# Feed-forward weights folded inside self-attention, loads spread over cross-attention, and new orders in self-attention and routing

## Chip, cores and metric

The kernel runs on one core of a Trainium2 chip. The metric is the device time of one execution in microseconds (us).

## What is computed

One perceiver layer over 128 batches of 32 tokens of width 256. Cut to what matters:

```python
x1 = x + cross_attention(layernorm(x), ctx)          # 257 keys per batch, 16 heads
a  = layernorm(x1)
# self-attention, per batch of 32 tokens, 8 heads
fid = dots(qq, kq) / (|qq| |kq|);  logit = 0.5 * fid * (1 + 0.1 sin(pi fid)) + 0.5 * q.k / sqrt(32)
v1 = layernorm(a + softmax(logit) @ v @ Wo) * g1 + beta1
qm = (v1 @ W1 + b1) @ Wm + bm                        # 8 "qubits" per token
qe = tanh(qm) * cos(qm * pi / 4)
ff = (qe @ Wqo + bqo) @ W2 + b2
x2 = x1 + layernorm(v1 + ff) * g2 + beta2
c  = layernorm(x2)
out = x2 + shared_expert(c) + sum over the top 8 of 16 experts(c), weighted by sigmoid gates
```

W1 (256x1024), Wm (1024x8), Wqo (8x1024) and W2 (1024x256) have nothing nonlinear between them in pairs, so the kernel multiplies them once: `w_m` = W1 Wm, `b_m` = b1 Wm + bm, and `w_ff` = Wqo W2 with its biases. These products are called the fold.

## The kernel before

Five blocks follow one another, each ended for all engines before the next begins.

**`phase_attend`**, cross-attention: 32 groups of 4 batches (`G` = 32) in a software pipeline, one group started per step; `scores` with running maxima on VectorE, `scores_t` again transposed for the exponentials, `weigh` with the values. The negated maxima of a group (`top_rows`, 12 KB) go back into the query tile by a DMA that `load_top` issues on SP's queue; `scores_t` (L254) waits for it. In step G-1 SP issues seven loads (`folds`, L183), in step G the 15 loads of the next block (`blocks_in`, L186). In step G+3 TensorE runs `fold` (L286, L289, L291) ahead of `weigh(i - 5, 2)` of that step; VectorE adds the biases in `fold_out`.

**`phase_blocks`**, self-attention: 16 pairs of groups (`N2` = 16), 256 tokens each. Step i of the loop on each engine works on pair i (`turn_an`, `attend`, `turn_a`, `keys`, `queries`, `values`), pair i-1 (`plain`, `to_qubits`, `norms`, `dots`, `spread_norms`), pair i-2 (softmax on VectorE and ScalarE), pair i-3 (`weigh`, `output`) and pair i-4 (`turn_v1`, `qubits`). The order is written out by hand on each engine; an engine waits in it, with nothing overtaking. `attend` has two halves; VectorE's `residual` (L1036) needs both. From there VectorE goes through statistics, the softmax sums of pair i-2, `normalise`, `inverse_norms` and `spread_out` (L1077), which releases `spread_norms` on TensorE (L819), then `turn_probs` and `residual2`, which releases `qubits`. The step's marker below is ScalarE's copy `an_t` (L931), the first of each step.

**`phase_qubits`**: tanh and cosine over all tokens. **`phase_route`**: 16 pairs again, three deep: `feed` with `w_ff`, layernorm, second layernorm (`outer`, `outer_statistics`, `deviation2` on GpSimd, `normalise_last` on ScalarE), `turn`, `gates`, `scores`, `selection` on GpSimd, `choose`, `keep`, `combine`. Beside it VectorE splits the first expert's weights in two parts (`convert`, three times). **`phase_experts`**: 17 experts over 8 tiles of 512 tokens, three products each.

The order on TensorE in a steady step of self-attention, from the loop at L881: `turn_an(i)`, `weigh(i-3,0)`, `plain(i-1,0)`, `to_qubits(i-1)`, `weigh(i-3,1)`, `plain(i-1,1)`, `attend(i,0)`, `attend(i,1)`, `weigh(i-3,2)`, `plain(i-1,2)`, `norms(i-1)`, `weigh(i-3,3)`, `dots(i-1,0)`, `plain(i-1,3)`, `dots(i-1,1)`, `output(i-3)`, `turn_v1(i-4)`, `turn_a(i)`, `spread_norms(i-1)`, `qubits(i-4)`, `keys(i)`, `queries(i)`, `values(i)`.

In routing VectorE's order is `low(i-3)`, `outer(i-1)`, `feed_out(i)`, `choose(i-2)`, `outer_statistics(i-1)`, `centre(i)`, `combine(i-2)`; GpSimd's is `deviation1(i)`, `selection(i-2)`, `deviation2(i-1)`, `keep(i-2)`.

## Time and profile before

| | us |
|---|---|
| median of 3 timed runs | 2126.86 (2125.63 to 2138.16) |
| profiled execution | 2141.01 |
| its span, first to last instruction | 2139.2 |
| granted TensorE clock, mean over the span | 0.931 |

```profile
PE 1957.9 (92%) x15662; PEld 1519.7 (71%) x15712; DVE 1288.2 (60%) x3127; ACT 786.3 (37%) x1382; POOL 333.0 (16%) x617
## 2 busy tenths in 40 slices
PE   4899999889999985657999999999999999999998
PEclk9999999979989885557999999999999999999999
```

PE is TensorE, PEld its weight loads, DVE VectorE, ACT ScalarE, POOL GpSimd, SP the engine that only issues DMAs. The first line is busy time and share of the span. The two others cut the span into 40 slices of 53.5 us: tenths of busy time, and tenths of the full TensorE clock granted. Cross-attention is the first eight or so slices, self-attention the next seven, routing three, the experts the rest.

### The profile page before, as it was taken

What the parts mean: (1) busy time and instruction counts of PE and PEld (TensorE: products, weight loads), DVE (VectorE), ACT (ScalarE), POOL (GpSimd) and SP (SyncE); (2) the same over time, 40 slices, a digit from 0 to 9 for tenths busy, and PEclk for the clock granted to TensorE, in tenths of its full rate; (3) what the DMA queues carried; (4) which work ended last, traced back from release to release, by engine and by line L of the source; (5) the groups of instructions that cost most, each with busy time, mean ns of one, the idle gap of its engine ahead of it and who ended that gap; (6) DMA issues with size and microseconds to landing.
All of it is one profiled execution on the core that took longest, in us unless ns stands there. A gap on an engine that the chain in (4) does not pass through costs nothing.

```text
span 2139.2 us, 40727 instructions
## 1 busy us (share of the span) xinstructions
PE 1957.9 (92%) x15662; PEld 1519.7 (71%) x15712; DVE 1288.2 (60%) x3127; ACT 786.3 (37%) x1382; POOL 333.0 (16%) x617
## 2 busy tenths in 40 slices
PE   4899999889999985657999999999999999999998
PEld 2444444357777763436888888888888888888887
DVE  4787877526777765664555555555555555555554
ACT  2666666615555442222222222222222222222222
POOL 4555555111221212330000000000000000000000
PEclk9999999979989885557999999999999999999999
DMA  5444453310101001100000000000000000000002
GB/s 167 132 143 141 136 147 110 122 41 22 32 23 31 27 8 59 30 21 15 15 16 15 15 1 15 16 16 7 9 16 16 16 1 15 15 16 1 1 11 69
DMA packets 67951, 91.53 MB, mean 43 GB/s; under 512 B 10288, under 2 KB 43696, under 8 KB 67504
## 3 DMA queue, kind: packets, MB, share of 16 engines
q1 hardware_dynamic: 46256, 51.04, 8.1%
q10 hardware_dynamic: 21504, 37.88, 5.7%
q8 instruction: 127, 2.08, 0.4%
q14 instruction: 64, 0.52, 0.1%
HBM read 73.78 MB, written 14.73 MB: 41 GB/s over the span
## 4 chain that ended last, share of the span: by engine, by line
PE 54%; issue 0%; DVE 0%; DVEq 0%
PE y_ps L1615 18%; PE gate_ps L1600 18%; PE up_ps L1600 18%; DVE q_all L1682 0%; DVEq L1573 0%
## 5 line engine op out<-in xcount | busy, mean ns | idle before, releaser
L1640 ACT ACTIVATE silu<-gate_ps 128x512 f32<-128x512 f32 x272 | 162.7, 598 | 844.4 <-PE gate_ps L1600 844.4
L1666 DVE TENSOR_TENSOR h<-up_ps,silu 128x512 f32<-128x512 f32 x272 | 188.2, 692 | 452.9 <-PE up_ps L1600 452.9
L1615 PE MATMUL y_ps<-w_hi,h_hi 128*128 128x256 f32 x1088 | 307.6, 283 | 1.6 <-issue 1.6
L1615 PE MATMUL y_ps<-w_lo,h_hi 128*128 128x256 f32 x1088 | 307.4, 283 | 0.0
L1615 PE MATMUL y_ps<-w_hi,h_lo 128*128 128x256 f32 x1088 | 307.4, 282 | 0.0
L1682 DVE SCALAR_TENSOR_TENSOR q_all<-y_ps,comb_all,q_all 128x256 f32<-128x256 f32 x544 | 238.0, 479 | 72.9 <-PE y_ps L1615 72.1
L510 DVE TENSOR_REDUCE top<-s_ps 128x1 f32<-128x257 f32 x512 | 196.3, 415 | 81.1 <-PE s_ps L245 80.7
L1615 PEld LDWEIGHTS y_ps<-w_hi,h_hi 128*128 128x128 f32 x1088 | 207.7, 191 | 7.7 <-issue 1.8
L1615 PEld LDWEIGHTS y_ps<-w_lo,h_hi 128*128 128x128 f32 x1088 | 207.4, 191 | 6.7
L1615 PEld LDWEIGHTS y_ps<-w_hi,h_lo 128*128 128x128 f32 x1088 | 208.1, 191 | 0.0
L1673 DVE TENSOR_TENSOR h_lo<-h,h_hi 128x512 fp32r<-128x512 f32 x272 | 185.4, 681 | 0.0
L379 ACT ACTIVATE probs<-t_ps 128x512 f32<-128x512 f32 x256 | 152.9, 601 | 84.4 <-PE t_ps L254 56.2
L1600 PE MATMUL gate_ps<-c_hi,w_hi 128*128 128x512 f32 x544 | 170.4, 394 | 3.8 <-PEq L54 3.8
L1600 PE MATMUL gate_ps<-c_hi,w_lo 128*128 128x512 f32 x544 | 172.0, 398 | 0.0
L1600 PE MATMUL up_ps<-c_lo,w_hi 128*128 128x512 f32 x544 | 171.8, 397 | 0.0
L1600 PE MATMUL gate_ps<-c_lo,w_hi 128*128 128x512 f32 x544 | 171.6, 397 | 0.0
L1600 PE MATMUL up_ps<-c_hi,w_lo 128*128 128x512 f32 x544 | 171.4, 396 | 0.0
L1600 PE MATMUL up_ps<-c_hi,w_hi 128*128 128x512 f32 x544 | 169.6, 393 | 0.0
L1634 ACT CAST h_hi<-h 128x512 fp32r<-128x512 f32 x272 | 166.4, 612 | 1.0 <-DVE h L1666 1.0
L245 PE MATMUL s_ps<-k_stack,q_stack 128*128 128x257 bf16 x512 | 113.0, 281 | 22.2 <-DVE top L510 12.8
L245 PEld LDWEIGHTS s_ps<-k_stack,q_stack 128*128 128x128 bf16 x512 | 42.1, 99 | 127.2 <-DVE top L510 89.9
L1600 PEld LDWEIGHTS gate_ps<-c_lo,w_hi 128*128 128x128 f32 x544 | 103.1, 189 | 24.6
(216 smaller groups left out, 3126.7 us busy)
## 6 DMA issues: line engine op xcount, KB each, us to landing
ctx_sb<-in_ctx_t ACTq DMA_DIRECT2D x32, 1028.0 KB, 6.3
raw<-in_experts SPq DMA_DIRECT2D x17, 768.0 KB, 4.2
parts_scratch<-kv_parts SPq DMA_DIRECT2D x96, 64.5 KB
k_stack<-parts_scratch SPq DMA_DIRECT2D x64, 96.8 KB
x_sb<-in_x ACTq DMA_DIRECT2D x32, 128.0 KB, 2.2
x_c<-in_x SPq DMA_DIRECT2D x16, 256.0 KB, 2.9
x_scratch<-x_b SPq DMA_DIRECT2D x16, 256.0 KB, 2.1
x_f<-x_scratch SPq DMA_DIRECT2D x16, 256.0 KB, 2.7
```

The lines of the kernel that those rows point to most:

```text
L245: nc.tensor.matmul(s_ps[:, n % SB, 0:KEYS], q_stack[:, g % QR, b, 4 * blk:4 * blk + 4, :].rearrange("p h t -> p (h t)"), k_stack[:, g % KR ...
L379: nc.scalar.activation(probs[:, g % 2, b, c, :], t_ps[:, n % 2, :], ACT.Exp).then_inc(s["exp_out"], 1)
L510: nc.vector.tensor_reduce(top[:, b, blk:blk + 1], s_ps[:, n % SB, 0:KEYS], AX, ALU.max).then_inc(s["top_out"], 1)
L1600: mm = nc.tensor.matmul(ps[u % 2][:], wp[:, e % 2, which, k, inner], t[cp][:, k, span], start=(i == 0), stop=(i == len(terms) - 1))
L1615: mm = nc.tensor.matmul(y_ps[j % 2][:, c, :], hp[:, 2 * (j % 2) + half, P * c:P * (c + 1)], wp[:, e % 2, 2, half, :], start=(i == 0), stop ...
L1634: nc.scalar.copy(h_hi[:, u % 4], h[:, u % 2]).then_inc(s["hi_out"], 1)
L1640: nc.scalar.activation(silu[:, u % 2], gate_ps[u % 2][:], ACT.Silu).then_inc(s["silu_out"], 1)
L1666: nc.vector.tensor_tensor(h[:, u % 2], up_ps[u % 2][:], silu[:, u % 2], ALU.mult).then_inc(s["h_out"], 1)
L1673: nc.vector.tensor_tensor(h_lo[:, u % 4], h[:, u % 2], h_hi[:, u % 4].bitcast(F32), ALU.subtract).then_inc(s["lo_out"], 1)
L1682: nc.vector.scalar_tensor_tensor(t["y_all"][:, g, :], y_ps[j % 2][:, c, :], t["comb_all"][:, g, e:e + 1], t["y_all"][:, g, :], ALU.mult, A ...
```

## The change

Cross-attention no longer folds. All 22 small weight tensors are in `blocks_in`, and SP issues one of them per step from step 6 on. Self-attention folds: `fold_in` in step 0 and `fold_shift` in step 1, both ahead of `turn_a`, into the bank of `output`, with `fold_out` on VectorE in step 1; `fold_back` at the head of step N2+1, after the last logits, into the bank of `plain`, with `fold_back_out`. Only 32 of `w_ff`'s rows are written, and `wqo_t` is loaded 32 columns wide. `output(0)` waits for the first folds.

On TensorE in self-attention `norms(i-1)` stands between the halves of `attend(i)`; `turn_v1(i-4)` ahead of `dots`, `output(i-3)` between the two `dots`, and `plain(i-1,3)` between `keys` and `queries`. On VectorE `norms_out(i-1)` stands ahead of `residual(i)`.

In routing VectorE's order becomes `outer(i-1)`, `feed_out(i)`, `outer_statistics(i-1)`, `choose(i-2)`, `centre(i)`, `low(i-2)`, `combine(i-2)`; one conversion stays in step 0 and two go to step N2. GpSimd takes `selection(i-2)` first. TensorE and ScalarE take the feed of the next pair after the gates. The loop is one step shorter. `g1`, `beta1` and `g2` are loaded once instead of twice over.

Left out of the diff below: the removal of `fold` and `fold_out` from `phase_attend`, the same functions' instructions in `fold_out` and `fold_back_out` of `phase_blocks`, names of semaphores, and the index `[:, 0]` that falls away from `g1`, `beta1` and `g2`.

```diff
@@ -107,8 +107,8 @@
         inv_sum = sb("inv_sum", [P, XH])

-        folds = {n: sb(n + "_a", list(w[n].shape)) for n in ("w1_t", "wm", "b1", "bm", "wqo_t", "w2", "b2")}
-        FC = w["wm"].shape[1]
+        ahead = list(t["blocks_in"])
+        AHEAD = 6

...
@@ -178,13 +177,9 @@
                         store_parts(i)
                         load_keys(i)
-                    if i == G - 1:
-                        for n, dst in folds.items():
-                            sp.dma_start(dst[:], w[n]).then_inc(folds_in, 16)
-                    if i == G:
-                        for n, dst in t["blocks_in"].items():
-                            sp.dma_start(dst[:], w[n]).then_inc(blocks_in, 16)
-                sp.wait_ge(blocks_in, 16 * len(t["blocks_in"]))
+                    if 0 <= i - AHEAD < len(ahead):
+                        sp.dma_start(t["blocks_in"][ahead[i - AHEAD]][:], w[ahead[i - AHEAD]]).then_inc(blocks_in, 16)
+                sp.wait_ge(blocks_in, 16 * len(ahead))

...
@@ -328,8 +310,6 @@
                     if in_range(i - 4):
                         scores_last(i - 4)
-                    if i == G + 3:
-                        fold()
                     if in_range(i - 5):
...
@@ -584,8 +557,6 @@
                     if in_range(i):
                         values_out(i)
-                    if i == G + 4:
-                        fold_out()

...
@@ -733,6 +705,23 @@
             @block.tensor
             def _(pe):
+                def fold_in(k):
+                    for f in range(FC):
+                        mm = nc.tensor.matmul(u_qm_ps[:, NQ * k:NQ * (k + 1)], loads["w1_t"][:, f, P * k:P * (k + 1)], loads["wm"][:, f, :],
+                                              start=(f == 0), stop=(f == FC - 1))
+                    mm.then_inc(s["folded"], 1)
+
+                def fold_shift():
+                    for f in range(FC):
+                        mm = nc.tensor.matmul(u_qm_ps[:, 16:16 + NQ], loads["b1"][:, f, :], loads["wm"][:, f, :], start=(f == 0), stop=(f == FC - 1))
+                    mm.then_inc(s["folded"], 1)
+
+                def fold_back():
+                    pe.wait_ge(s["logit_out"], N2)
+                    for f in range(FC):
+                        mm = nc.tensor.matmul(plain_ps[0:32, 0:D], loads["wqo_t"][:, f, :], loads["w2"][:, f, :], start=(f == 0), stop=(f == FC - 1))
+                    mm.then_inc(s["folded"], 1)
+
                 def turn_an(i):
...
@@ -852,6 +841,8 @@
                 def output(i):
                     pe.wait_ge(s["att_out"], 2 * (i + 1))
+                    if i == 0:
+                        pe.wait_ge(s["fold_out"], 3)
                     if i >= 2:
...
@@ -879,6 +870,8 @@

                 for i in range(N2 + LAST):
+                    if i == N2 + 1:
+                        fold_back()
                     if in_range(i):
...
@@ -893,22 +886,29 @@
                     if in_range(i):
                         attend(i, 0)
+                    if in_range(i - 1):
+                        norms(i - 1)
+                    if in_range(i):
                         attend(i, 1)
                     if in_range(i - 3):
                         weigh(i - 3, 2)
                     if in_range(i - 1):
                         plain(i - 1, 2)
-                        norms(i - 1)
                     if in_range(i - 3):
                         weigh(i - 3, 3)
+                    if in_range(i - 4):
+                        turn_v1(i - 4)
                     if in_range(i - 1):
                         dots(i - 1, 0)
-                        plain(i - 1, 3)
-                        dots(i - 1, 1)
                     if in_range(i - 3):
                         output(i - 3)
-                    if in_range(i - 4):
-                        turn_v1(i - 4)
+                    if in_range(i - 1):
+                        dots(i - 1, 1)
+                    if i == 0:
+                        fold_in(0)
+                        fold_in(1)
+                    if i == 1:
+                        fold_shift()
                     if in_range(i):
...
@@ -918,6 +918,9 @@
                         keys(i, 0)
                         keys(i, 1)
+                    if in_range(i - 1):
+                        plain(i - 1, 3)
+                    if in_range(i):
                         queries(i, 0)
...
@@ -1172,11 +1185,10 @@
                     if in_range(i - 1):
                         spread_keys(i - 1)
+                        norms_out(i - 1)
                     if in_range(i):
                         residual(i)
                         statistics(i)
-                    if in_range(i - 1):
-                        norms_out(i - 1)
                     if in_range(i - 2):
...
@@ -1194,6 +1206,10 @@
                         scale(i - 1)
                         fidelity(i - 1)
+                    if i == 1:
+                        fold_out()
+                    if i == N2 + 1:
+                        fold_back_out()
                     if in_range(i - 3):
...
@@ -1293,7 +1309,7 @@

         N2 = G // 2
-        LAST = 3
+        LAST = 2
         in_range = lambda i: 0 <= i < N2
...
@@ -1352,10 +1368,10 @@

                 for i in range(N2 + LAST):
+                    if in_range(i - 2):
+                        selection(i - 2)
                     if in_range(i):
                         deviation1(i)
-                    if in_range(i - 2):
-                        selection(i - 2)
                     if in_range(i - 1):
...
@@ -1398,13 +1414,15 @@
                     mm.then_inc(s["gate_sum"], 1)

+                turn_qubits(0)
+                feed(0)
                 for i in range(N2 + LAST):
-                    if in_range(i):
-                        turn_qubits(i)
-                        feed(i)
                     if in_range(i - 2):
                         turn(i - 2)
                         gates(i - 2)
+                    if in_range(i + 1):
+                        turn_qubits(i + 1)
+                        feed(i + 1)

...
@@ -1435,13 +1453,14 @@
                     nc.scalar.activation(score[:, i % 2].rearrange("p j e -> p (j e)"), gate_ps[:, 0:2 * NE], ACT.Sigmoid).then_inc(s["score_out"], 1)

+                qubits_out(0)
                 for i in range(N2 + LAST):
-                    if in_range(i):
-                        qubits_out(i)
                     if in_range(i - 2):
                         normalise_last(i - 2)
                         c_out(i - 2)
                         scores(i - 2)
+                    if in_range(i + 1):
+                        qubits_out(i + 1)

...
@@ -1523,25 +1542,24 @@
                 dve.wait_ge(s["cleared"], 1)
                 for i in range(N2 + LAST):
-                    if in_range(i - 3):
-                        low(i - 3)
                     if in_range(i - 1):
                         outer(i - 1)
                     if in_range(i):
                         feed_out(i)
+                    if in_range(i - 1):
+                        outer_statistics(i - 1)
                     if in_range(i - 2):
                         choose(i - 2)
-                    if in_range(i - 1):
-                        outer_statistics(i - 1)
                     if in_range(i):
                         centre(i)
-                    if in_range(i - 2):
-                        combine(i - 2)
                     if i == 0:
                         convert(0)
+                    if i == N2:
                         convert(1)
-                    if i == 1:
                         convert(2)
+                    if in_range(i - 2):
+                        low(i - 2)
+                        combine(i - 2)

...
@@ -1712,7 +1730,8 @@
         }
         t["blocks_in"] = {n: sb(n + "_c", list(w[n].shape)) for n in ("w_concat", "wq_self", "wk_self", "wv_self", "w_c2q", "b_qk", "b_c2q", "b_v",
-                                                                      "bo", "mask_c", "same", "ident_s", "wo", "g1", "beta1")}
+                                                                      "bo", "mask_c", "same", "ident_s", "wo", "g1", "beta1",
+                                                                      "w1_t", "wm", "b1", "bm", "wqo_t", "w2", "b2")}
         t["w_m"] = sb("w_m", [P, KT, NQ])
...
@@ -1776,7 +1795,7 @@
         experts[:, :, i] = both.transpose(0, 2, 1).reshape(NE + 1, KT, P, D).transpose(0, 2, 1, 3)

-    wqo = np.zeros((FF, P), np.float32)
+    wqo = np.zeros((FF, 32), np.float32)
     wqo[:, 0:NQ] = a["L0_attn_Wqo"].T
...
@@ -1796,11 +1815,11 @@
         "b_qk": np.ascontiguousarray(np.concatenate([a["L0_attn_bq"].reshape(KT, P), a["L0_attn_bk"].reshape(KT, P)]).T),
         "b_c2q": a["L0_attn_bc2q"].reshape(SH * NQ, 1).copy(),
-        "wo": rows(a["L0_attn_Wo"]), "g1": twice(a["L0_attn_g1"]), "beta1": twice(a["L0_attn_beta1"]),
+        "wo": rows(a["L0_attn_Wo"]), "g1": spread(a["L0_attn_g1"]), "beta1": spread(a["L0_attn_beta1"]),
         "w1_t": chunks(a["L0_attn_W1"].T), "wm": chunks(a["L0_attn_Wm"]),
         "b1": np.ascontiguousarray(np.broadcast_to(chunks(a["L0_attn_b1"].reshape(FF, 1)), (P, FF // P, P))),
         "bm": spread(a["L0_attn_bm"]), "wqo_t": wqo, "w2": chunks(a["L0_attn_W2"]), "b2": b2,
-        "g2": twice(a["L0_attn_g2"]), "beta2": twice(a["L0_attn_beta2"]),
+        "g2": spread(a["L0_attn_g2"]), "beta2": twice(a["L0_attn_beta2"]),
         "experts": experts,
         "gate": rows(np.ascontiguousarray(a["L0_ffn_gate_w"].T)), "gate_bias": twice(a["L0_ffn_expert_bias"]),
         "b_v": np.ascontiguousarray(a["L0_attn_bv"].reshape(KT, P).T), "bo": twice(a["L0_attn_bo"]),

```

## Rows read from the trace of the kernel before

**Rows 1.** Busy time by stage: us and instructions of each engine, granted clock, DMA.
```profile
447.60:818.00 370.40, 343.27 (x5792) 264.75 (x5792) 248.83 (x544) 177.88 (x288) 76.12 (x96) 0.87 0.09 26
818.00:980.60 162.60, 88.44 (x288) 59.62 (x288) 102.12 (x462) 46.98 (x101) 47.30 (x130) 0.50 0.12 36
980.60:2139.20 1158.60, 1152.42 (x6528) 1007.79 (x6528) 629.85 (x1184) 302.49 (x545) 0.00 (x0) 1.00 0.05 15
```

**Rows 2.** Timeline of one self-attention step: start us, us, engine, instruction [idle before].
```profile
544.50 0.59 ACT L931 COPY an_t<-turn_ps 128x512 f32<-128x512 f32 x1
...
550.01 0.69 DVE L1036 TENSOR_TENSOR x<-x_k_ps,x_c 128x512 f32<-128x512 f32 x1 [0.67 <-PE x_k_ps L750]
550.17 0.48 PE L834 MATMUL plain_ps<-qk 32*32 32x32 f32 x32
550.58 1.05 PE L801 MATMUL n_ps<-mask,squares 64*128 64x8 f32 x8
...
554.42 1.60 DVE L1077 TENSOR_TENSOR spread<-inv,ident_s_c 128x512 f32<-128x512 f32 x1
...
556.07 1.13 PE L819 MATMUL att_r_v_ps<-spread,same_c 128*128 128x512 f32 x2
...
564.15 0.59 ACT L931 COPY an_t<-turn_ps 128x512 f32<-128x512 f32 x1
```

**Rows 3.** Timeline of routing: one step, then the last two stages of its drain.
```profile
849.81 0.20 POOL L1324 TENSOR_TENSOR var_eps_f<-mean_var_f,eps 128x2 f32<-128x2 f32 x1 [3.79 <-DVE mean_var_f L1458]
850.09 0.69 POOL L1328 TENSOR_TENSOR rstd_f<-var_eps_f,half 128x2 f32<-128x2 f32 x1
...
850.99 0.25 POOL L1346 TENSOR_TENSOR select<-score,gate_bias_f 128x32 f32<-128x32 f32 x1 [0.21 <-ACT score L1436]
...
853.19 0.35 POOL L1332 TENSOR_TENSOR var_eps_h<-mean_var_h,eps 128x2 f32<-128x2 f32 x1 [1.95 <-DVE mean_var_h L1482]
...
860.03 0.25 POOL L1346 TENSOR_TENSOR select<-score,gate_bias_f 128x32 f32<-128x32 f32 x1 [0.21 <-ACT score L1436]
...
970.70 0.20 POOL L1332 TENSOR_TENSOR var_eps_h<-mean_var_h,eps 128x2 f32<-128x2 f32 x1 [1.95 <-DVE mean_var_h L1482]
...
977.14 0.25 POOL L1346 TENSOR_TENSOR select<-score,gate_bias_f 128x32 f32<-128x32 f32 x1 [4.97 <-ACT score L1436]
```

**Rows 4.** Timeline of the end of cross-attention and the first instruction of self-attention.
```profile
404.03 0.61 PE L254 MATMUL t_ps<-q_stack,k_stack 128*128 128x512 bf16 x1 [4.07 <-DMA q_stack<-top_rows]
...
426.63 4.56 PE L286 MATMUL in_ps<-wm_a,w_t_a 128*128 128x8 f32 x32
426.92 0.59 ACT L384 ACTIVATE probs_last<-t_ps 128x512 f32<-128x512 f32 x1
...
431.05 3.56 PE L289 MATMUL in_ps<-wm_a,b_a 128*128 128x8 f32 x16
...
434.46 6.23 PE L291 MATMUL in_ps<-w_a,wqo_t_a 128*128 128x256 f32 x16
...
447.68 0.63 PE L741 MATMUL turn_ps<-ident,q_all 128*128 128x128 f32 x4 [2.28 <-PEq L54]
```

**Rows 5.** Timeline of self-attention: `turn_a` of step 0, then step 17.
```profile
455.73 1.12 PE L758 MATMUL turn_ps<-ident,a 128*128 128x128 f32 x4 [3.77 <-DVE a L1054]
...
791.84 0.69 DVE L1100 SCALAR_TENSOR_TENSOR logit<-sine,plain_ps 128x512 f32<-128x512 f32 x1
...
795.41 3.78 PE L859 MATMUL u_qm_ps<-wo_c,att_t 128*128 128x256 f32 x8 [3.95 <-ACT att_t L996]
```

**Rows 6.** `turn_ps` by tile: the 16 copies `an_t`, ns, first and last start.
```profile
L931 ACT COPY an_t<-turn_ps x16: 586/592/592, 448.3 to 754.0; 128x512 f32<-128x512 f32 x16
```

**Rows 7.** Busy time as in rows 1, of ten microseconds of self-attention.
```profile
610.00:620.00 10.00, 10.00 (x255) 8.40 (x255) 8.08 (x17) 5.62 (x9) 3.73 (x4) 0.85 0.01 2
```

**Rows 8.** Timeline of routing: one conversion of expert weights in the fill.
```profile
829.25 0.43 DVE L1520 CAST w_hi<-raw 128x512 fp32r<-128x512 f32 x1 [0.90 <-DMA raw<-in_experts]
...
829.71 0.69 DVE L1522 TENSOR_TENSOR w_lo<-raw,w_hi 128x512 fp32r<-128x512 f32 x1
```

38 lines of the change are left out of this document (14 added, 24 removed).

## Prediction

> **What bounds the kernel now.** I read the busy time by stage first, then the order of time inside each stage. [rows 1] cut the execution into its later stages: 370.4 us of self-attention (`phase_blocks`), 162.6 us of routing, 1158.6 us of experts; 447.6 us of cross-attention stand before them. The experts are 99% TensorE at the full clock and the diff does not touch them, so only the other 980 us can move.
>
> In self-attention TensorE is busy 343 of 370 us, so it looks like the bound. [rows 2] show something narrower. A step at full clock lasts 564.15 - 544.50 = 19.65 us, and one loop is tight in it: the second half of `attend` releases VectorE's residual (550.01); VectorE runs without a gap to the end of `spread` (554.42 + 1.60 = 556.02); TensorE has nothing left to do and starts `spread_norms` at 556.07; then come keys, queries, values and the next step's work up to `attend`. TensorE work inside this loop costs time; TensorE work between the end of `attend` and `spread_norms` is covered.
>
> In routing [rows 1] no engine is full: TensorE 54%, VectorE 63%, clock 0.50 throughout. [rows 3] show why: one `select` starts at 850.99 and the next at 860.03, a latency loop of 9.04 us through GpSimd, ScalarE, TensorE and VectorE, entered again only when `choose` has ended and the second statistics (L1478) follow it.
>
> At the end of cross-attention two pieces stand bare [rows 4]: TensorE idles 4.07 us for `top_rows`, whose small transfer was queued among 22 weight loads, and 64 instructions of `fold` hold it from 426.63 to 440.69.
>
> **The change, part by part.** *Fold out of cross-attention.* The last `weigh` of group 30 needs the exponentials that end at 426.92 + 0.59 = 427.51 and waits in TensorE's order until 440.69. Without `fold` it starts at about 427.6: -13.1 us. VectorE's four fold instructions fall in its waits: 0.
>
> *Weights one per step.* No burst, so the 4.07 us wait goes: -4.1 us. The 22 loads now lie in steps 6 to 27, each one more issue on SP's queue behind `load_keys` and ahead of the next step's `load_top` and `store_parts`. Keys and top rows are ordered at least a step ahead of their use, and what waits for SP is only this. I take +0.5. The lower bound is 0; the upper is one late `top_rows` like the one seen for each of the three or four large arrays, 4 x 4.07 = +16, far off because the burst had 22 loads in flight and here there is one.
>
> *`fold_in` in step 0.* 32 instructions of 128x8 between `attend` and `turn_a`. There TensorE idles 3.77 us for `a` [rows 5]. Such instructions took 4.56/32 = 0.14 us at mostly full clock and 3.56/16 = 0.22 at half [rows 4]: 4.5 to 7.0 us, so +0.7 to +3.2. The stretch follows idle time; I take +3. `fold_shift` in step 1 is 16 x 0.14 to 0.22 = 2.2 to 3.5 us before `turn_a(1)`, which waits for VectorE anyway: 0, at worst +1.5.
>
> *`fold_back` in the drain.* It is put ahead of everything in step 17 and waits for the last logits, which end at 791.84 + 0.69 = 792.53 [rows 5]. Behind it are queued the last two `weigh`, with `att_t`, `output` and all that VectorE does for the last pairs. Its 16 instructions took 6.2 us in `fold` [rows 4]: to 798.8. Then `weigh(14)`, an estimate of 2 us from four groups of 32 small matmuls like the `plain` of 0.48, and `att_t`, an estimate of 1 us from ScalarE's 0.59 for 512 columns [rows 2]: `output(14)` at 802 instead of 795.41, +6.4. The old `output` there ran at 3.78 us for 8, half clock, and 3.95 us of idle time stood before it; dense work just ahead may give back up to half of the next two, 3.6. `turn_v1` ahead of `output` also takes a piece off each drain step. I take +4, bounds +1 and +7.
>
> *Order in the steady step.* `norms` (0.99 us from start to start of the next group, 1.05 for itself, [rows 2]) moves between the two halves of `attend`: into the loop. `plain(.,3)` (0.41 from 550.17 to 550.58) moves from covered time to between keys and queries: into the loop too. `turn_v1` and `output` between the `dots` change places inside covered time: 0. `norms_out` ahead of `residual` takes some 0.1 us off VectorE's chain. New loop: 19.65 + 0.99 + 0.41 - 0.1 = 20.95 us, with about 1 us of idle TensorE before `spread_norms`. The old mean over 15 steps [rows 6] is (754.0 - 448.3)/15 = 20.38, that is 0.73 above the full-clock step, since the clock falls for some microseconds in most steps (0.85 in the ten microseconds of [rows 7]) and `output` and the turns are slow there. In the new order part of such a fall lies over the new idle microsecond. If the new step is 20.95 flat: 15 x 0.57 = +8.6; if the falls cost as before on top: 15 x 1.3 = +19.5. I take +13.
>
> *Routing.* The second statistics now stand before `choose`, so they no longer wait for it. The loop left is on GpSimd: `select`, then `deviation1` of a later pair, then `deviation2` of the next, then ScalarE, TensorE, `select`. From [rows 3]: 0.20 + (850.78 - 849.81) + (860.03 - 853.19) = 0.20 + 0.97 + 6.84 = 8.0 us. Where GpSimd's two small operations ran undisturbed (970.70 to 977.14) the last term is 6.44: 7.6 us. VectorE's 5.7 us of work a step is not the limit. I take 7.9, because `centre` still runs beside `deviation2`: 15 x (9.04 - 7.9) = -17.1, bounds -15.6 and -21.6. Two conversions leave the fill (each start to start about 0.43 + 0.69 = 1.1, [rows 8]) for a gap in step 16: -2.1. One step less of drain, last `low` no longer behind `combine`: -0.4. Routing: -19.6.
>
> By the Trainium skill (SBUF — State Buffer, "Who interferes with whom"), a VectorE instruction with two SBUF inputs and a GpSimd instruction that reads SBUF exclude each other, and the one issued first keeps the interface. The trace agrees: `var_eps_h` took 0.35 us beside `centre` and 0.20 alone [rows 3]. By that rule alone the step is 8.0 and routing gives 1.5 us less than I take.
>
> *Others.* `g1`, `beta1`, `g2` at half size, `wqo_t` at a quarter, order of ACT and PE in routing: off every loop above, 0.
>
> **Sum**, against the profiled execution: -13.1 - 4.1 + 0.5 + 3 + 4 + 13 - 19.6 = -16.3 us. That execution took 2141.0 us (span 2139.2 and 1.8 around it), the median of the timed runs is 2126.86. The 14 us between them may be clock falls that the timed runs did not have; then the old step is nearer 19.65 and the reordering costs the full 1.3 a step, 6 us more. The difference carries over as about -16: 2111 us.
>
> **Rivals.**
> *A, forecast: the longer loop takes back most of the fold and routing gain.* 2111. For it: VectorE's residual starts 0.04 us behind `attend`, `spread_norms` 0.05 behind `spread` [rows 2].
> *B: the new order does what an interleaving of wide and narrow matmuls may do, the clock stays up and the steps take the 20.95 at most.* Then +8.6 or less for the order, fold costs at their lower bounds (+0.7, +1), routing at its better bound (-24): -13.1 - 4.1 + 8.6 + 1.7 - 24 = -31: 2096. Against it: 20.95 already assumes full clock, and TensorE has more idle time than before.
> *C, the other side: the clock falls where the loop is bare.* Behind the new gap come `spread_norms`, `qubits`, keys, queries. If the clock halves there for as long as in the stretch seen (0.85 over ten microseconds is 3 us at 0.50, [rows 7]), each step pays 1.5 more. Against a run without falls before: -13.1 - 4.1 + 0.5 + 7 - 19.6 + 15 x (1.3 + 1.5) = +12.7: 2140. It decides, no gain left, from an order that costs 29.3/15 = 1.95 us a step on. For it: the whole of routing, with its gaps, stays at 0.50 [rows 1]. The Trainium skill (TensorE: Matmul & The Clock Gate, "HAM oscillation — how this bites in real kernels") says that gaps between bursts of matmuls make the clock fall again; it speaks against an order that opens a gap. Routing agrees with it; self-attention shows falls without such gaps, in [rows 7] with TensorE busy 10.00 of 10 us, so gaps are not the whole of it.
> *D: loads in the steady cross-attention are not hidden.* At 0.5 us for each of 22 steps, 10.5 more than in the sum: 2121. Against: DMA engines are half idle there and rings are three to five deep.
>
> **Numbers.** A 0.55, B 0.25, C 0.10, D 0.10. Predicted 2111. The range takes in B's time and D's and stops short of C's: 2093 to 2129; A's own range is 2103 to 2120. One per cent (21 us) is about what a measurement of this kernel tells from no change. Faster by more than 1% (below 2105.6): B and a tenth of the rest, 0.33. Slower by more than 1% (above 2148): half of C, 0.05. Within: 0.62.
>
> **What would show it.** Self-attention's `an_t` copies 20.9 to 21.5 us apart, with about 1 us of TensorE idle before `spread_norms`, released by `spread`; apart by 20 or less, the loop is read wrongly. Routing's `select` 7.6 to 8.0 us apart; 9 would mean that another edge closes the loop. No wait for `top_rows` over 1 us at the end of cross-attention; first `turn_an` about 17 us earlier. `fold_back` at 792.5 or so after the shift, `output(14)` late by 3 to 7 us. Experts unchanged within 2 us. The forecast falls if the clock in self-attention leaves its mean of 0.87 by more than 0.05 either way.

## The result and the profile after

The changed kernel takes 2122.99 us (median of 20 runs, 2114.19 to 2132.29) where the kernel before, on the same chip, takes 2131.57 (20 runs): ratio 0.995, 95% interval 0.9938 to 0.9962. That is 8.6 us by the medians and 10.7 by the ratio, within 1%, as forecast; but only half to two thirds of the 16 us that the sum gave. Against the predicted 2111 us it is 12 us more, and 4.7 of these are the kernel before: its median over 20 runs is 2131.57, where the forecast started from the 2126.86 of three. The profiled execution was the slowest of the 20, 2132.29 us, and is compared here with the profiled one of before, 2141.0. Three executions of the kernels below (6446.84 us of old_loop, which was the one traced, 3756.26 of best_plain3 and 2222.4 of best_old_order) ran in a slow state; they are left out of the ratios, but not out of the medians of the table.

**Stages.** Busy time by stage of the changed kernel, to be set beside [rows 1]; the columns are the same: stretch and length, busy us of PE, PEld, DVE, ACT and POOL, granted clock, DMA share, GB/s.

```profile
437.10:826.60 389.50, 357.46 (x5856) 257.68 (x5856) 249.79 (x548) 178.52 (x288) 76.09 (x96) 0.91 0.08 25
826.60:972.20 145.60, 88.42 (x288) 59.61 (x288) 102.25 (x462) 46.99 (x100) 47.78 (x130) 0.50 0.13 40
972.20:2130.50 1158.30, 1152.08 (x6528) 1007.54 (x6528) 629.64 (x1184) 302.49 (x545) 0.00 (x0) 1.00 0.04 15
```

Self-attention starts 10.5 us earlier and ends 8.6 later: it is 19 us longer, though its clock rose from 0.87 to 0.91. Routing is 17 shorter at an unchanged 0.50. The experts did not move.

**Self-attention.** Timeline of one step at full clock, to be set beside [rows 2]:

```profile
564.28 0.59 ACT L934 COPY an_t<-turn_ps 128x512 f32<-128x512 f32 x1
...
568.76 1.06 PE L790 MATMUL n_ps<-mask,squares 64*128 64x8 f32 x8
...
570.91 0.69 DVE L1049 TENSOR_TENSOR x<-x_k_ps,x_c 128x512 f32<-128x512 f32 x1 [0.87 <-PE x_k_ps L739]
...
575.20 1.60 DVE L1090 TENSOR_TENSOR spread<-inv,ident_s_c 128x512 f32<-128x512 f32 x1
...
576.85 1.12 PE L808 MATMUL att_r_v_ps<-spread,same_c 128*128 128x512 f32 x2 [0.77 <-DVE spread L1090]
...
585.50 0.59 ACT L934 COPY an_t<-turn_ps 128x512 f32<-128x512 f32 x1
```

The step is 21.22 us, where it was 19.65. Counted from its `an_t`, the residual starts at 6.63 us (5.51 before), `spread` at 10.92 (9.92), `spread_norms` at 12.57 (11.57): the microsecond of `norms` runs through VectorE's chain and comes out as TensorE's wait of 0.77 us.

The granted clock of two steps of the changed kernel (same columns as above):

```profile
585.00:607.00 22.00, 20.54 (x372) 14.73 (x373) 16.30 (x36) 11.88 (x20) 4.79 (x6) 1.00 0.09 26
607.00:630.00 23.00, 21.82 (x379) 15.54 (x383) 15.65 (x35) 11.22 (x19) 4.78 (x6) 0.93 0.08 25
```

In the last ten intervals between copies of `an_t` the old kernel had nine with a fall of the clock (20.6 or 22.8 us instead of 19.65), the new one has two (22.9 instead of 21.23). So the falls left as the step grew.

**Cross-attention.** Timeline of SyncE's queue and of what waited, where `w1_t` (`w_t_c`) was loaded and where `w2` (`w_c`) was:

```profile
276.17 0.41 SPq L181 DMA_DIRECT2D w_t_c<-in_w_t  x1
...
276.83 0.76 SPq L165 DMA_DIRECT2D q_stack<-top_rows  x1
...
278.41 0.45 ACTq L321 DMA_DIRECT2D ctx_sb<-in_ctx_t  x1
...
280.45 0.60 ACT L364 ACTIVATE probs_last<-t_ps 128x512 f32<-128x512 f32 x1 [0.29 <-PE t_ps L256]
...
285.37 0.63 PE L191 MATMUL in_ps<-ident,xn 128*128 128x128 f32 x2 [3.90 <-DMA q_stack<-top_rows]
...
297.93 0.60 ACT L364 ACTIVATE probs_last<-t_ps 128x512 f32<-128x512 f32 x1 [0.29 <-PE t_ps L256]
...
341.31 0.41 SPq L181 DMA_DIRECT2D w_c<-in_w  x1
...
341.76 0.76 SPq L165 DMA_DIRECT2D q_stack<-top_rows  x1
...
349.40 0.61 PE L249 MATMUL t_ps<-q_stack,k_stack 128*128 128x512 bf16 x1 [3.59 <-DMA q_stack<-top_rows]
```

The 12 KB of `top_rows` are issued 0.66 and 0.45 us behind a load of 1 MB and arrive about 8 us later; TensorE waits, and `probs_last` comes 17.48 us after its predecessor instead of 11.76 (the other pair: 344.96 to 362.57, 17.61). Before and during the first wait, and just behind it, the changed kernel shows:

```profile
280.00:284.00 4.00, 1.47 (x14) 0.35 (x13) 2.88 (x10) 0.76 (x2) 0.58 (x1) 0.96 0.98 357
284.00:291.00 7.00, 5.63 (x28) 4.26 (x33) 2.57 (x8) 3.44 (x7) 0.22 (x1) 0.54 0.30 80
291.00:298.00 7.00, 6.38 (x64) 2.73 (x64) 4.65 (x15) 4.26 (x8) 6.30 (x12) 1.00 0.28 70
```

The DMA engines are full (0.98), TensorE is 37% busy, and then its clock stands at 0.54 up to 291: the wait of 3.9 us costs 5.7, since most of the work behind it runs at half clock. The weights are not alone on the DMA engines: in every step ScalarE's queue loads 1 MB of context (`ctx_sb`, here at 278.41), which delays nothing by itself (DMA share 0.53 in the two steps before). Whether the 12 KB wait in SyncE's queue or for the DMA engines that both megabytes share, no run separates.

**End of cross-attention**, beside [rows 4]: no fold, and no wait for `top_rows`.

```profile
430.47 0.59 ACT L364 ACTIVATE probs_last<-t_ps 128x512 f32<-128x512 f32 x1
...
437.12 0.98 PE L730 MATMUL turn_ps<-ident,q_all 128*128 128x128 f32 x4 [2.28 <-PEq L54]
...
442.35 6.83 PE L710 MATMUL u_qm_ps<-wm_c,w_t_c 128*128 128x8 f32 x32
...
449.03 1.09 PE L747 MATMUL turn_ps<-ident,a 128*128 128x128 f32 x4
```

**Drain and routing**, beside [rows 5] and [rows 3], again the timeline of the changed kernel: `fold_back`, then two neighbouring `select`s (849.04 and 857.15) and the last two.

```profile
798.99 5.34 PE L722 MATMUL plain_ps<-w_c,wqo_t_c 128*32 128x256 f32 x16 [3.96 <-DVE logit L1113]
...
849.04 0.25 POOL L1362 TENSOR_TENSOR select<-score,gate_bias_f 128x32 f32<-128x32 f32 x1 [5.17 <-ACT score L1454]
...
850.19 0.47 POOL L1348 TENSOR_TENSOR var_eps_h<-mean_var_h,eps 128x2 f32<-128x2 f32 x1
850.62 0.44 POOL L1349 TENSOR_TENSOR minus_h<-none_f,mean_var_h 128x2 f32<-128x2 f32 x1
...
857.15 0.25 POOL L1362 TENSOR_TENSOR select<-score,gate_bias_f 128x32 f32<-128x32 f32 x1 [4.96 <-ACT score L1454]
...
962.48 0.25 POOL L1362 TENSOR_TENSOR select<-score,gate_bias_f 128x32 f32<-128x32 f32 x1 [4.96 <-ACT score L1454]
...
969.22 0.25 POOL L1362 TENSOR_TENSOR select<-score,gate_bias_f 128x32 f32<-128x32 f32 x1 [4.97 <-ACT score L1454]
```

### The profile page after: what moved, and what is told of

Its sections match the earlier page's. It is cut to its first block, busy times and chain, and to the rows that moved or that the text cites. A ratio compares the mean times of both kernels' runs of the same rounds, so it can differ in the third digit from the quotient of the medians.

```text
span 2130.5 us, 40727 instructions
## 1 busy us (share of the span) xinstructions
PE 1961.6 (92%) x15662; PEld 1503.8 (71%) x15712; DVE 1287.7 (60%) x3127; ACT 785.7 (37%) x1382; POOL 333.6 (16%) x617
## 4 chain that ended last, share of the span: by engine, by line
PE 54%; issue 0%; DVE 0%; DVEq 0%
PE y_ps L1633 18%; PE gate_ps L1618 18%; PE up_ps L1618 18%; DVE q_all L1700 0%; DVEq L1591 0%
## 5 line engine op out<-in xcount | busy, mean ns | idle before, releaser
L1633 PE MATMUL y_ps<-w_hi,h_hi 128*128 128x256 f32 x1088 | 307.6, 283 | 1.6 <-issue 1.6
```

The lines of the kernel that those rows point to most:

```text
L1633: mm = nc.tensor.matmul(y_ps[j % 2][:, c, :], hp[:, 2 * (j % 2) + half, P * c:P * (c + 1)], wp[:, e % 2, 2, half, :], start=(i == 0), stop ...
```

## The experiments

Eleven kernels were run, one of them twice. Each ratio is to the kernel before on the same chip, so a run stands against the changed kernel by 0.995; 0.001 is 2.1 us. *Loop* is the first to the last copy of `an_t`, *flat* the interval without a fall of the clock, *falls* the intervals with one among the last ten. All three come from one profiled execution each.

| kernel | median us | ratio, 95% interval | loop us | flat us | falls |
|---|---|---|---|---|---|
| before | 2131.57 | 1 | 305.7 | 19.65 | 9 |
| changed | 2122.99 | 0.995, 0.9938 to 0.9962 | 320.6 | 21.23 | 2 |
| old_loop, old_loop_look | 2113.77, 2115.70 | 0.990, 0.9879 to 0.9921; 0.9905, 0.9873 to 0.9936 | 306.7 | 19.6 | 9 |
| norms_back | 2112.31 | 0.9893, 0.9871 to 0.9915 | 307.8 | 20.16 | 4 |
| loads_behind_top | 2114.97 | 0.9914, 0.9893 to 0.9935 | 316.8 | 21.23 | 1 |
| loads_split | 2120.45 | 0.9926, 0.9904 to 0.9949 | 321.1 | 21.23 | 2 |
| back_in_fill | 2118.78 | 0.9922, 0.9900 to 0.9943 | 317.1 | 21.23 | 4 |
| old_route | 2139.80 | 1.0029, 1.0015 to 1.0044 | 315.8 | 21.23 | 1 |
| best_old_order | 2103.79 | 0.9842, 0.9821 to 0.9863 | 307.6 | 19.7 | 9 |
| best_norms | 2104.04 | 0.9832, 0.9807 to 0.9858 | 306.2 | 20.17 | 2 |
| best_parted | 2103.61 | 0.9842, 0.9819 to 0.9865 | 307.6 | 19.6 | 8 |
| best_dots | 2104.25 | 0.9850, 0.9823 to 0.9877 | 319.9 | 19.59 | 9 |
| best_plain3 | 2111.62 | 0.9880, 0.9851 to 0.9909 | 311.8 | 20.17 | 6 |

### What the order of the self-attention step costs

**old_loop** puts TensorE's order of the step, and `norms_out`, back as they were and keeps the folds where the change has them:

```diff
                         attend(i, 0)
-                        norms(i - 1)
                         attend(i, 1)
                         weigh(i - 3, 2)
                         plain(i - 1, 2)
+                        norms(i - 1)
                         weigh(i - 3, 3)
-                        turn_v1(i - 4)
                         dots(i - 1, 0)
+                        plain(i - 1, 3)
+                        dots(i - 1, 1)
                         output(i - 3)
-                        dots(i - 1, 1)
+                        turn_v1(i - 4)
...
                         keys(i, 1)
-                        plain(i - 1, 3)
```

> The changed kernel with TensorE's and VectorE's order of the self-attention step put back as it was before; the folded products stay where the change put them, the routing stays new. Theory A (the new order of the step is what took the gain back: 15 steps of 21.37 us where there were 20.38): the loop from the first to the last copy of an_t falls from 320.6 to about 306, with the short falls of the granted clock of the kernel before back in it, and the whole falls by 14.8, from 2123.0 to 2108. Rival (the loop is longer because of the folded weights or of the data's new place, not because of its order): the loop stays at 320, the time at 2123. Second rival (the falls of the clock came from something else than the old order's density, and stay away): 15 steps of 19.65 us, 294.8 in all, the time 2097.

It ran 0.005 below the changed kernel, 10.7 us (uncertain by 5), where 14.8 was expected. For its trace it was run again as **old_loop_look**:

> The same kernel as old_loop (new folds and routing, the self-attention step in its old order), for a trace of its loop. What is open: it ran 10 us faster than the changed kernel by the ratios, as norms_back did (11.5), though its full-clock step should be another 0.5 us shorter than the 20.16 of norms_back. Theory A: full-clock steps of 19.65, as before, with a short fall of the granted clock in nearly every step from the sixth on, a mean near 20.4 and 306 us in all. Rival: the falls are of one execution and not of the order, the mean is 19.9 or less and the loop 298.

A step of it (busy time, columns as above; the step before shows the same 20.71 us and 0.92):

```profile
621.00:642.00 21.00, 20.71 (x389) 16.29 (x376) 15.85 (x36) 11.05 (x18) 4.77 (x6) 0.92 0.09 27
```

The same step cut at its fall (busy time):

```profile
621.00:629.00 8.00, 8.00 (x271) 5.78 (x258) 5.32 (x13) 5.48 (x8) 0.88 (x2) 1.00 0.02 4
629.00:633.00 4.00, 4.00 (x14) 3.24 (x15) 3.93 (x8) 0.00 (x0) 2.94 (x2) 0.57 0.00 0
633.00:640.00 7.00, 7.00 (x38) 5.93 (x37) 4.71 (x14) 4.11 (x8) 0.95 (x2) 1.00 0.26 77
```

TensorE is busy without a gap before the fall, in it and behind it.

Theory A holds for the loop: it is 306.7 us, its steps are 20.6 us with a fall of the clock in nearly each, as before the change. The new order costs 13.9 us in the loop and 10.7 in the time. The falls belong to the order, not to the execution or to the folds: three traces of the old order (before, old_loop_look, best_old_order) have nine each, five of the new one have one to four.

**norms_back** takes `norms` alone out of `attend`:

```diff
                         attend(i, 0)
-                    if in_range(i - 1):
-                        norms(i - 1)
-                    if in_range(i):
                         attend(i, 1)
...
                         plain(i - 1, 2)
+                        norms(i - 1)
```

(and VectorE's `norms_out` back behind `statistics`).

> The changed kernel with the norms alone moved back from between the two halves of attend to behind the third plain product, and VectorE's copy of them behind the statistics again. Theory: the norms between the halves make the residual, and with it VectorE's chain to the spread, about 1.0 us later in each step, which is where TensorE waits (0.77 us before spread_norms). The full-clock step falls from 21.23 to about 20.2, the wait at spread_norms goes, the loop falls by 15 us (to 305 to 308 if some falls of the clock come back), the time from 2123.0 to about 2109. Rival (the step is set by plain 3 and the queries' copy at its end, and the wait at spread_norms is slack that moves elsewhere): step 20.9 to 21.2, time 2118 to 2123.

Its timeline, the end of VectorE's chain in a step whose `an_t` starts at 616.88:

```profile
622.33 0.69 DVE L1047 TENSOR_TENSOR x<-x_k_ps,x_c 128x512 f32<-128x512 f32 x1 [0.67 <-PE x_k_ps L739]
...
626.73 1.59 DVE L1088 TENSOR_TENSOR spread<-inv,ident_s_c 128x512 f32<-128x512 f32 x1
...
628.42 1.09 PE L808 MATMUL att_r_v_ps<-spread,same_c 128*128 128x512 f32 x2
```

The residual is back at 5.45 us into the step, `spread_norms` at 11.54 without a wait, the flat step at 20.16 as forecast (20.2), the time 12.2 us below the changed kernel. This one move carries nearly all of what the new order costs. What is left to 19.65, 0.51 us, is the fourth `plain` behind `keys`: best_plain3 below, which moves only that, has 20.17 too.

### What the weight loads cost

**loads_behind_top** issues each load right behind `load_top`, ahead of `store_parts`:

```diff
                         load_top(i - 3)
+                    if 0 <= i - AHEAD < len(ahead):
+                        sp.dma_start(t["blocks_in"][ahead[i - AHEAD]][:], ...
                     if in_range(i):
                         store_parts(i)
                         load_keys(i)
-                    if 0 <= i - AHEAD < len(ahead):
-                        sp.dma_start(t["blocks_in"][ahead[i - AHEAD]][:], ...
```

> The changed kernel with one edit on SyncE's queue: the weight load of each cross-attention step is issued right behind load_top and ahead of the stores of the parts, not behind load_keys and so right ahead of the next load_top. Theory: the two arrays of 1 MB (w1_t and w2) delayed the 12 KB of top_rows by 8 us in two steps, 5.7 us each of the step and its fall of the clock; both steps go back to 11.76 us and the time falls by 11, from 2123.0 to 2112. Rival A (the 1 MB holds whatever comes behind it in the queue; now the keys' parts and k_stack are late, and these have two steps of slack or not): if the slack isn't there, the steps stay long by 3 to 6 us each and the time is 2117 to 2125. Rival B (the steps were long for another reason, such as TensorE's clock alone): steps of 17.5 stay, 2123.

The step of `w2` is mended (11.75 and 11.89 us around it), the one of `w1_t` is not: 17.11 us, now with TensorE waiting for `k_stack` too. Its timeline:

```profile
264.82 0.43 SPq L178 DMA_DIRECT2D w_t_c<-in_w_t  x1
265.90 3.06 SPq L150 DMA_DIRECT2D parts_scratch<-kv_parts  x3
...
276.33 2.22 SPq L161 DMA_DIRECT2D k_stack<-parts_scratch  x3
...
283.41 0.28 PE L240 MATMUL s_ps<-k_stack,q_stack 128*128 128x257 bf16 x1 [2.63 <-DMA k_stack<-parts_scratch]
...
285.63 0.63 PE L191 MATMUL in_ps<-ident,xn 128*128 128x128 f32 x2 [1.93 <-DMA q_stack<-top_rows]
```

What came behind the megabyte was late again; here it was the stores and with them the next loads. So rival A is right for one of the two arrays, and the gain was 7.7 us by the ratio instead of 11. **loads_split** therefore also cuts `w1_t` and `w2` in four pieces and `b1` in two, one piece a step, from step 4 on:

```diff
+            pieces = {"w1_t": 4, "w2": 4, "b1": 2}.get(n, 1)
+            size = list(w[n].shape)[1] // pieces
...
+                    ahead.append((dst[:, size * p:size * (p + 1)], w[n][:, size * p:size * (p + 1)]))
...
-        AHEAD = 6
+        AHEAD = 4
```

> The changed kernel with the weight loads behind load_top and w1_t and w2 cut in four pieces of 256 KB, b1 in two, one piece a step. Theory: what loads_behind_top left (a step of 17.1 us where w1_t came, TensorE waiting for k_stack and top_rows) was the size of the load; with pieces of 256 KB, like those of the other weights, which cost nothing, both long steps are gone, and the cross-attention's last copy comes 11 us earlier than in the changed kernel; with the long step at 90 us counted apart, the time falls to 2112 (ratio to before about 0.990). Rival (a transfer of that step has another reason to be late, such as the context's or x's own load): one step of over 14 us stays near 280 us, time 2116 or more.

TensorE's waits between 110 and 400 us, first of loads_split, then of the changed kernel (us in total, times, longest):

```profile
PE s_ps L248 <- DVE top L498: 12.0, 27, 0.6
PE m_ps L232 <- DVE top_rows L517: 9.7, 24, 0.4
```

```profile
...
PE in_ps L191 <- DMA q_stack<-top_rows: 4.5, 2, 3.9
PE t_ps L249 <- DMA q_stack<-top_rows: 3.9, 2, 3.6
```

No wait for a DMA is left, and every interval between two copies `probs_last` from the fourth to the 27th takes 11.73 to 11.86 us: that the size of the load makes the long steps is shown. The time fell by only 5.1 us, where 11 was expected, with an uncertainty of the same size (the intervals 0.9904 to 0.9949 and 0.9938 to 0.9962 overlap), and it is not below that of loads_behind_top (0.9914): what cutting is worth in the whole time is not shown. Two things make 11.6 too large a price. The delay differs between executions: over the five traces with whole loads as the change has them the long steps add 11.6 (changed), 8.9 (norms_back), 7.2 (old_route), 9.7 (old_loop_look) and 5.0 us (back_in_fill), 8.5 in the mean. And 11.6 was read in the slowest of 20 executions.

### Drain and routing

**back_in_fill** moves `fold_back` from the drain to step 2, into the free columns of the bank that `fold_in` uses:

```diff
-                    if i == N2 + 1:
-                        fold_back()
...
                     if i == 1:
                         fold_shift()
+                    if i == 2:
+                        fold_back()
```

> The changed kernel with the product of wqo_t and w2 moved from the drain (behind the last logit, ahead of the weighing) into the third step of the fill, in a free part of the bank that the other folds use. Theory: in the drain it cost 3.9 us (first copy of an_t to last qubits, less the loop); in the third step TensorE waits 1.5 and 0.8 us for VectorE anyway, so its 2.7 us cost 0.4 to 1.2 there. Gain 2.5 to 3.5 us, ratio to before 0.9935. Rival (the drain was longer for its lower clock and not for the product): gain 0 to 1.

From the last copy of `an_t` to the last `qm_all` it took 744.83 to 808.39 = 63.56 us, the changed kernel 67.08, the kernel before 63.23: the drain is back where it was. Over all traces the drain takes 66.5 to 67.8 us with `fold_back` in it and 61.8 to 64.8 without. The fill did not pay for it: first copy to the fifth, 76.7 us, where the four other traces with this order of the step took 78.8 to 83.1. The ratio gives 6.0 us, uncertain by 5; the 3.5 of the drain is what the trace shows.

**old_route** is the changed kernel with the old `phase_route`; of its differences the first on the loop is:

```diff
                 for i in range(N2 + LAST):
-                    if in_range(i - 2):
-                        selection(i - 2)
                     if in_range(i):
                         deviation1(i)
+                    if in_range(i - 2):
+                        selection(i - 2)
```

> The changed kernel with the routing phase of the kernel before. Theory: the new routing is worth 16.9 us by the two traces (routing's start to the experts' first matmul), so the time rises from 2123.0 to 2140, above the kernel before (2131.6) by 8. Rival (part of those 16.9 us came from the clock or from the later start, not from the order): the rise is 8 to 12, 2131 to 2135.

Its `select`s are 9.03 us apart again (timeline):

```profile
844.55 0.25 POOL L1362 TENSOR_TENSOR select<-score,gate_bias_f 128x32 f32<-128x32 f32 x1 [0.21 <-ACT score L1452]
...
853.58 0.25 POOL L1362 TENSOR_TENSOR select<-score,gate_bias_f 128x32 f32<-128x32 f32 x1 [0.21 <-ACT score L1452]
```

It is slower than the changed kernel by 0.0079 of the time before, 16.8 us, what the two traces gave (16.9), and slower than the kernel before (1.0029): without its routing the change loses. The rival is excluded.

### All mends together, and the falls of the clock

**best_old_order** joins three edits shown above: those of old_loop, loads_split and back_in_fill.

> All the mends together: new routing, folds in the fill, loads in pieces behind load_top, the self-attention step in its old order. If they add up: 10 (order) + 11 (loads) + 3 (drain) below the changed kernel: 2123.0 less 24, about 2099, ratio to before 0.985. If the granted clock takes part of it back, 2103 to 2108.

Ratio 0.9842: 33.7 us below the kernel before and 23 below the changed one. The mends add up: their ratios taken one by one give 10.7 + 5.1 + 6.0 = 21.8. Its loop has the nine falls again, about one microsecond each; three kernels tried to be rid of them. **best_norms** has the edit of norms_back in place of that of old_loop.

> As best_old_order, but the self-attention step in the order of norms_back: the norms behind the third plain product as before the change, while the fourth plain product, the turn of v1 and the second half of dots stand where the change put them. The traces so far: the old order runs full-clock steps of 19.65 us, but with a 3.4 us fall of the granted clock in each (20.6 a step, falls beginning just behind the run of small products from weigh 2 to dots, 3.25 us long); norms_back ran 20.16 with three falls in ten steps. Theory A (the falls go with the long run of small products, and this order cuts it to 2.05 us by the turn of v1): ten steps of 20.16 with few falls, loop 5 us shorter than in best_old_order (307.6), about 302, time 2099 (ratio 0.982). Rival (the falls come with a TensorE that never waits, whatever the order): the falls come back when the rest of the loop is mended too, and the loop is 308 or more.

A step of it (busy time) holds the full clock with TensorE busy 19.71 of 20 us:

```profile
573.00:593.00 20.00, 19.71 (x362) 14.61 (x362) 15.31 (x35) 10.92 (x19) 4.78 (x6) 1.00 0.09 29
```

Two falls in ten, so the rival "a TensorE that never waits" is out: TensorE hardly waits here, and the clock holds. But the loop is 306.2 us, not 302: against best_old_order its last eleven steps are 3.4 us shorter, its first four 1.9 us longer, and 0.9832 cannot be told from 0.9842.

**best_parted** moves one piece of best_old_order, `turn_v1`, from behind `output` to ahead of `dots`, in the middle of the small products:

```diff
+                        turn_v1(i - 4)
                         dots(i - 1, 0)
                         plain(i - 1, 3)
                         dots(i - 1, 1)
                         output(i - 3)
-                        turn_v1(i - 4)
```

> best_old_order with one edit: the turn of v1 (four 128x128 transposes, 0.6 us) goes from behind output to ahead of dots, into the middle of the run of small products. Nothing else moves; TensorE's work and its waits are the same, and output still waits for att_t, whose copy ends 8.4 us into the step. Theory A (the falls of the clock go with the length of the run of small products: 3.25 us unbroken before, now 2.05 and 1.4): full-clock steps stay 19.65 to 19.9 and the falls go in most steps; the loop goes from 307.6 to 297 to 301, the time from 2103.8 to 2094 to 2098. Rival (the falls come with a TensorE that never waits): a fall in each step stays, steps of 20.6, the time 2103.8 within its noise.

Eight falls of ten and an unchanged time: theory A falls. **best_dots** moves the second half of `dots` behind `output` as well:

```diff
                         plain(i - 1, 3)
-                        dots(i - 1, 1)
                         output(i - 3)
+                        dots(i - 1, 1)
```

> best_parted with one edit more: the second half of dots (16 products, 0.6 us) goes from ahead of output to behind it. Against best_norms only the fourth plain product differs (here it stands with dots, there behind keys). So far: small products between attend and output 3.3 us: falls in 8 of 10 steps (best_parted); 2.9 us: in 3 of 10 (best_norms). Theory (what counts is how much of small products stands between the two large ones): here it is about 2.9 to 3.0 us, so 3 to 5 falls in ten steps, full-clock steps 19.8 to 20.1, the loop 299 to 303, the time 2097 to 2102. Rival (the fourth plain product behind keys is what kept the clock, by TensorE's load there): falls in 8 of 10 steps as in best_parted, loop 308, time 2104 to 2106.

At full clock this order costs nothing (19.59 us), but nine of ten steps have a fall, three of them a long one (steps of 25.9 to 26.2 us). The traced execution took 2119.14 us against a median of 2104.25, so its loop of 319.9 us is not that of most of its executions. So the amount of small products between `attend` and `output` does not decide either; the rival that put it down to the fourth `plain` holds here. **best_plain3** moves only that one, in best_old_order:

```diff
                         dots(i - 1, 0)
-                        plain(i - 1, 3)
                         dots(i - 1, 1)
...
                         keys(i, 1)
+                        plain(i - 1, 3)
```

> best_old_order with one edit: the fourth plain product alone goes behind keys, where the change has it; dots, output and the turn of v1 stay in the old order. Price at full clock by the trace of the changed kernel: 0.41 us a step, so 20.0 to 20.1. Theory (the amount of small products between attend and output, now about 2.9 instead of 3.25 us): 3 to 5 falls in ten steps, loop 303 to 305, time 2099 to 2102. Rival (it is the second half of dots or the turn of v1 that counts): falls stay in 8 or more of ten steps, steps of 21.1, loop 313, time 2108 to 2110.

Two steps of it, busy time:

```profile
572.00:592.00 20.00, 19.45 (x362) 14.61 (x362) 15.37 (x34) 10.94 (x19) 4.79 (x6) 1.00 0.10 29
615.00:636.00 21.00, 20.66 (x363) 15.95 (x362) 15.36 (x34) 10.96 (x19) 4.79 (x6) 0.92 0.09 27
```

Three steps at full clock, then six of the next seven with a fall (21.1 to 22.8 us), and a ratio of 0.9880: this order is not faster than any of the other four, and 8.1 us slower than best_old_order, with an uncertainty nearly as large. Neither theory fits alone. What stands over all traces: with the fourth `plain` next to `dots`, eight or nine intervals of ten have a fall; with it behind `keys`, one to six, each counted in one execution of a kernel. What in that order keeps the clock stays open, and so does whether another order has 19.65 us and no falls.

## Why the prediction was right, and where its terms were wrong

The terms of the sum beside what the two traces show:

| term | predicted us | measured us | how read |
|---|---|---|---|
| fold out | -13.1 | -14.1 | last `probs_last` to `turn_an`: 20.76 to 6.65 |
| burst stall | -4.1 | -5.0 | step of group 29: 14.20 to 9.23 |
| 22 loads | +0.5 | +11.6 | 17.48 + 17.61 - 2 x 11.76 |
| not forecast | 0 | -3.1 | an early long step 17.50 to 15.96, and small pieces |
| `fold_in` + order | +16 | +14.9 | loop 305.7 to 320.6 |
| `fold_back` | +4 | +3.9 | last `an_t` to last `qm_all`: 63.23 to 67.08 |
| routing | -19.6 | -16.9 | last `qm_all` to the experts: 163.37 to 146.46 |
| sum | -16.3 | -8.7 | spans 2139.2 and 2130.5 |

**Loads: mechanism seen, size wrong.** The part "weights one per step" took +0.5 and kept one late `top_rows` for each large array only as the upper end (16 us). The reason given, that one load in flight is not 22, looked at the number and not at the size: the 12 KB behind 1 MB came some 8 us later. Two of the 22 loads did so, 11.6 us in this trace and 8.5 in the mean of five; the other 20, `b1` with its 512 KB among them, cost nothing that shows. Rival D had the right place (2121 against 2122.99 measured) but the wrong mechanism, a small price for each of 22 steps. By the traces this one term (11.1 us too low, 8.0 by the mean of five) is more than the whole difference between the sum and the result; by the times loads_split gives 5.1 of it back.

**Order of the step: the sum right, the parts shifted.** The forecast of the bare loop was 20.95 us; it is 21.23. `norms` came out at 1.00 where 0.99 - 0.1 was taken, because the earlier `norms_out` saved nothing at `spread`; from `keys` to `queries` it was 0.47 for the 0.41 of `plain`, and `queries` to `values` took 0.12 more. Against that, +13 had counted a part of the old falls on top, and the falls went (nine to two). There rival B was right in its mechanism, the clock stays up, and wrong in the time (2096): the step came out above the 20.95 us that it took at most, the order cost 13.9 us in the loop and not 8.6, and B needed every other term at its best end. The real price is 15 x 1.58 = 23.7 us, less the 10.9 that the old loop lies above 15 x 19.65, plus the 2.1 that the new one lies above 15 x 21.23: 14.9. That +16 came so near was luck in part, since a step priced too low and falls priced too high made up for each other. old_loop shows that the price of the order was real: undone, it gives 10.7 us.

**Rival C** wanted the clock to fall behind the new gap. The gap is there (0.77 us), and in eight of the last ten steps the clock did not fall behind it. In the other two it did: in the step from 606.74 the gap ends at 619.32, and the clock is 0.64 from 621 to 623 us and 0.50 from 623 to 625.

**Drain and `fold_in`.** `fold_back` waited for the last logits as described, took 5.34 us, the first 3.4 of them at half clock, and cost 3.9; back_in_fill gives 3.5 back. Its `output(14)` starts 9.1 us behind the start of the last `logit`, where it was 3.6: 5.5 later, within the 3 to 7 forecast. It then took 1.99 us at full clock instead of 3.78, as the forecast allowed. `fold_in` ran 6.83 us at a low clock, and from the first `an_t` to `turn_a` it is 10.90 us instead of 7.39: +3.5 for the +3 taken. But that is this execution: of the twelve traces with `fold_in`, six have 10.9 us there and six have 6.6 to 7.9, no more than before. So +3 was a fair price in half of them and 3 too much in the others, and old_loop_look, the old order with the folds, has a loop only 1.0 us longer than the kernel before.

**Routing: size a little off.** Steps of 8.10 us, not 7.9: 14 x 0.2 = 2.8 us less, of which the last interval (6.74 us, was 8.64) gives 0.8 back; from the first `select` to the last it is -15.0 for the -17.1 taken. The fill gave 1.4 for 2.1, the end 0.5 for 0.4. The choice of 7.9 over the 8.0 that the rows gave was the mistake. From `select` the pieces are 0.21 + 0.94 + 6.96, where 0.20 + 0.97 + 6.84 was read; the 0.12 more is in `var_eps_h`, which takes 0.47 us beside `centre` where it took 0.35. The rule of the Trainium skill quoted there (SBUF — State Buffer, "Who interferes with whom") was the better guide: by it the step was 8.0.

**What the prediction had no term for** is the difference between executions. The step near 90 us took from 11.4 to 19.3 us in the 13 traces of the table. In best_old_order, the longest, TensorE waits there 4.3 us for `k_stack` and 0.7 for `top_rows`. The kernel before, which has no weight loads there, had it at 17.5. All five kernels named best had it long (16.9 to 19.3); they begin their weight loads two steps earlier, but so does loads_split, which had it at 11.35. That was not followed up.

**The signs named in advance.** Seen: steps of 21.23 us, a wait of 0.77 before `spread_norms`, `output(14)` 5.5 us late, experts within 0.3 us, no wait for `top_rows` at the end of cross-attention, a clock of 0.91 in self-attention. Missed: `select` 8.10 apart (8.0 was the upper end), and the first `turn_an`, which came 10.6 us earlier and not 17, because of the two late loads.

## What to carry to other kernels

Spreading loads over the steps is not enough: look at the largest of them and at what small, urgent transfer is issued on the same queue behind it, and cut it to pieces no larger than those that cost nothing: that took the waits out of the trace here, though the time shows the gain only at the edge of its uncertainty. Before an operation is moved into a tight loop, follow the chain that it delays through the other engine: `norms` of 1.05 us cost 1.0 in each of 15 steps, though TensorE did no more work than before. And a fall of the clock that an order causes must be priced with the order: here the longer step without a fall (21.23 us) and the shorter step with one (20.6) differed by 0.6 us, not by the 1.6 of their full-clock lengths.

## What the runs showed of the hardware

- A transfer of 12 KB issued 0.45 to 0.66 us behind one of 1 MB on the same queue reached its reader about 8 us later, while the DMA share stood at 0.98 with another 1 MB from ScalarE's queue in it. Cut into 256 KB, the same bytes delayed nothing. Whether `top_rows` on another queue would have been spared was not tried.
- The clock fell with TensorE fully busy, and held with it idle at times. The old step, TensorE busy 20.71 of 21 us, had 0.92 in each step; the changed one, with 0.77 us of waiting in each, had 1.00 in most; and best_norms, busy 19.71 of 20 us, had 1.00 as well. The Trainium skill (TensorE: Matmul & The Clock Gate, "HAM oscillation — how this bites in real kernels") puts such falls down to idle gaps between groups of matmuls. The wait of 3.9 us in cross-attention agrees with it (0.54 behind it, at 284 us). In self-attention only the two falls of the changed kernel stand behind such a gap (0.77 us, some 2 us earlier), and the same gap was followed by none in eight steps; the falls of the old order come with none (old_loop_look, TensorE busy 8.00 of the 8 us ahead of it).
- Small products of different kinds overlapped on TensorE almost for free. From `weigh(.,3)` to `output` the kernel before takes 551.57 to 553.15 = 1.58 us with both halves of `dots` and the fourth `plain` between them; in norms_back the same without `plain` takes 0.38 + 0.57 + 0.57 = 1.52 us from start to start. Behind `keys`, `plain` cost 0.51 us a step (flat steps of 20.16 and 19.65 us). The step does not show the overlap by itself, since in both orders VectorE's `spread` ends just before `spread_norms` starts.
